# Two-layer attention with a two-phase expert FFN: routing one to three steps earlier, choice and block table cut into four pieces

## The chip, the cores and the metric

The kernel runs on one core of one Trainium2 chip. The metric is the device time of one execution in microseconds; the median of three runs before the change is 407.88 us (406.26 to 412.71).

## The reference

Four sequences of 512 tokens with 128 features (x) and four contexts of 77 rows go through two layers. All arithmetic is f32.

```
x = x + attention0(layernorm(x), ctx)        # 16 heads of 8, softmax over 77 keys, scores * tau + delta
x = x + V2(gelu(V1(U1 x') + b1) U2) + b2     # x' = layernorm(x), rank 32, 512 hidden
x = x + attention1(layernorm(x), ctx)
x' = layernorm(x)                            # expert FFN of layer 1
probs = softmax(x' @ gate.T)                 # 8 experts
top 2 experts per token, lower index first at a tie
y = sum over both: prob * (relu(x' w1[e] + b1[e]) w2[e] + b2[e])
x = x + y
```

## The kernel before, in words

**One schedule.** The attention of one sequence in one layer is a round: rounds 0 to 3 are layer 0, rounds 4 to 7 layer 1, batch b of layer 1 is round 4 + b. The list `SCHEDULE` (line 144) names all work in one order, and TensorE, VectorE and ScalarE each walk through it and issue their own part of every item; semaphores join them. So an item that one engine has to wait for holds up all that stands behind it on that engine. The list is `BEFORE_0`, the rounds of layer 0, `BETWEEN`, the rounds of layer 1 and `LATE`. GpSimd and SP (SyncE) have orders of their own, written out at lines 594 to 743.

**A round** has eight steps (r, p) of two heads each (`round_step`, line 70). A step does the scores of two heads (TensorE, L1196), their exponentials (ScalarE, L756), and one of the things beside them: products with the values (L1209), the transposes "nt" and "bt", the output product "o" (L1218) and the residual "resid" (VectorE, L923) of the round before, at steps that `ends_at` gives; for the round after, the query product "q" (L1310), its two halves "qh" and "ql", and sixteen items "a": a product (L1185) and a maximum on VectorE (L942), from which "mt" and "mx" make the row maxima that SP spreads. `BESIDE` and `ROUTE_AT` add items to single steps.

**Layer norm.** "stats" (VectorE, L890 and L893) takes mean and variance, GpSimd's `norm` the reciprocal root (L654 to L664) and, where ScalarE applies it, also a shift (L669, L673). "apply" is on VectorE (L902) for the norms in `ON_VECTOR`, else on ScalarE (L795). Norms 0 to 3 belong to attention 0, 4 to 7 to the FFN, 8 to 11 to attention 1, 12 to 15 to the experts. "tr" transposes the result for attention, "ftr" for the FFN, and "xt" copies it out of PSUM.

**FFN of layer 0**, per batch: "ftr", "fp" (product L1362, pstack on ScalarE L814, subtraction on VectorE L1003), "hidden" (four products L1373, four Gelu on ScalarE L821), "fq" (L1380, copy L1008), "fo" (L1388, sum L1013). Most of it lies in `BETWEEN`, beside the end of round 3 and the start of round 4.

**Routing of a batch:** "stats"; "tile 0" to "tile 3" (ScalarE, L841) write the normalised rows to xm; "transpose" (L1174, copy L847); "logits" (L1233, VectorE L1035 and L1036); "exp" (ScalarE L850); "choose" (VectorE, L1042 to L1061, twelve operations, most waiting for the one before: ranks, the two chosen, and the flag that "count" waits for); "count" (TensorE, L1243 and L1244); "place" (VectorE, L1070 to L1078): the rows' places. After it GpSimd's `scatter_rows` sends the 512 rows twice, in eight indirect DMAs (L648), to `sorted_rows` in HBM.

**Phases and blocks.** Batches 0 and 1 are phase 0, batches 2 and 3 phase 1. In a phase the rows stand sorted by expert, each expert padded to whole blocks of 128: 24 blocks a phase, 48 in all. The block table (`block_table`, L1086 to L1114, on one partition of VectorE) says for each block where its rows are and whose expert it is. `pad_experts` reads eight places (L476) and sends a block of zero rows for each (L477). Phase 0's even experts are padded by SP and its odd ones by ScalarE ("pads"), phase 1's all by SP, after its loads 0 to 23. SP then loads block n's rows (`load_block`, L583); the first load of a phase waits for pads, both batches' rows and the table (L579, L581, L582), and every load n for result n - 8 to be weighed.

**A block** (`block_at`): TensorE transposes the rows of block n + 1 (L1250), does the first product of block n (four blocks of L1257, eight records) and the second of block n - 1 (L1265). VectorE copies expert n's weights (L1124, after reading a register), the transposed rows of block n + 1 (L1119) and finishes block n - 2 (L1129, L1130), for which it waits until result n - 10 has left the same slot. ScalarE does the Relu (L862) and weighs (L854). GpSimd sends each result (`send_results`, L729) by an indirect DMA. SP reads the sums back, VectorE adds them ("combine", L1148 and L1150).

**The late order.** In `LATE` stand, after attention: the whole table of phase 0, the routing of batch 2 up to its choice and count, six products with zeros ("warm", L1281), "first rows" (block 0's rows), "place" of batch 2, block 0, and then the routing of batch 3 between blocks 0 to 6, "table 1" behind block 8.

## Time and profile before

| | before |
|---|---|
| median of three runs | 407.88 us |
| profiled execution | 406.39 us, of it span 404.6 us |
| TensorE products / weight loads busy | 304.1 us (75%) / 204.4 us (51%) |
| VectorE / ScalarE / GpSimd busy | 209.8 (52%) / 198.4 (49%) / 143.0 us (35%) |
| mean granted TensorE clock | 0.899 |

Times in the trace are microseconds from the span's start. A timeline row gives start, busy time, engine (PE is TensorE, DVE VectorE, ACT ScalarE, POOL GpSimd, SPq and ACTq queues that issue DMAs), the line of the kernel, the operation, output <- inputs, the count of merged instructions, and in brackets how long the engine idled before and who ended that. A granted clock of 1.00 is 2.4 GHz, 0.50 is 1.2 GHz; a stretch with both shows a value between.

### The profile page before, as it was taken

Reading aid. Unit: us, or ns where it says so; the run is one execution under the profiler, and the core shown is the slowest. Engines: PE = TensorE matmul, PEld = TensorE weight load, DVE = VectorE, ACT = ScalarE, POOL = GpSimd, SP = SyncE. Lnnn points to the kernel's source line nnn. Section 1 sums busy time; section 2 is a strip of 40 time slices with the busy share of each in tenths; the row PEclk is TensorE's granted clock in tenths of the full one; section 3 lists DMA queues with packets and bytes.
Section 4 is the critical chain, followed back from the end, with each engine's and each line's share of the span. In section 5 each row is a group of like instructions: output and inputs, shape, how many; then the busy total and the mean of one; then the engine's idle time right before and its main releaser. Section 6 shows DMA issues by size and latency. Waiting matters only on the chain.

```text
span 404.6 us, 7108 instructions
## 1 busy us (share of the span) xinstructions
PE 304.1 (75%) x1794; PEld 204.4 (51%) x1794; DVE 209.8 (52%) x732; ACT 198.4 (49%) x485; POOL 143.0 (35%) x189
## 2 busy tenths in 40 slices
PE   6888788888666664888877965569659976999960
PEld 3344354444243231535444433248559966998950
DVE  7676465736415455546555358433764533556522
ACT  7114665765543322385664833016336662766750
POOL 5670610403205103240010735335357541545450
PEclk9998999999986896699999798578978996999995
DMA  7323020169000211022000102211113232252314
GB/s 232 130 89 109 12 79 5 48 218 386 2 2 0 81 52 32 2 83 79 6 0 5 36 23 79 69 51 51 50 57 89 72 90 61 71 175 71 103 39 163
DMA packets 19698, 30.37 MB, mean 75 GB/s; under 512 B 4354, under 2 KB 12586, under 8 KB 19370
## 3 DMA queue, kind: packets, MB, share of 16 engines
q1 hardware_dynamic: 16490, 23.59, 17.6%
q0 software_dynamic: 2608, 5.67, 4.0%
q10 hardware_dynamic: 560, 0.65, 0.5%
q8 instruction: 16, 0.26, 0.3%
q14 instruction: 24, 0.20, 0.2%
HBM read 15.54 MB, written 8.91 MB: 60 GB/s over the span
## 4 chain that ended last, share of the span: by engine, by line
PE 53%; DVE 20%; issue 8%; ACT 7%; DMA 4%; POOL 4%; SPq 2%; DVEq 1%; ACTq 0%; POOLq 0%
PE mring L1257 9%; PE sc L1265 8%; PE nd L1209 7%; PE sc L1196 6%; PE mring L1185 5%; DVE maxima L942 4%; PE ring L1174 3%; DVE xn L902 3%; PE ring L1310 2%; PE sc L1281 2%; PE ring L1218 2%; PE ring L1325 2%; DVE ln_stats L890 2%; ACT probs L756 2%; POOL ln_pow L658 2%
## 5 line engine op out<-in xcount | busy, mean ns | idle before, releaser
L756 ACT ACTIVATE probs<-sc 77x512 f32<-77x512 f32 x128 | 68.3, 589 | 47.2 <-PE sc L1196 47.2
L862 ACT ACTIVATE probs<-mring,e_b 128x128 f32<-128x128 f32 x192 | 54.8, 368 | 65.3 <-PE mring L1257 65.3
L942 DVE TENSOR_REDUCE maxima<-mring 128x4 f32<-128x308 f32 x128 | 56.3, 474 | 44.1 <-PE mring L1185 40.9
L729 POOL DMA_INDIRECT results<-probs,goes_to x48 | 48.3, 1006 | 57.6 <-ACT probs L854 55.7
L1257 PE MATMUL mring<-xs,hid 128*128 128x128 f32 x384 | 55.8, 292 | 14.4 <-DVE hid L1124 14.2
L1257 PEld LDWEIGHTS mring<-xs,hid 128*128 128x128 f32 x384 | 50.7, 206 | 16.3 <-DVE hid L1124 16.2
L654 POOL TENSOR_SCALAR ln_var<-ln_mv 128x4 f32<-128x4 f32 x16 | 3.8, 241 | 152.5 <-DVE ln_mv L893 152.4
L1265 PE MATMUL sc<-w,probs 128*128 x384 | 55.0, 289 | 0.6 <-ACT probs L862 0.5
L1196 PE MATMUL sc<-qs,ka 128*77 128x512 f32 x128 | 49.8, 465 | 4.6 <-ACT probs L756 4.6
L1185 PE MATMUL mring<-ka,qs 128*128 128x308 f32 x128 | 42.7, 383 | 12.0 <-DVE maxima L942 10.4
L1265 PEld LDWEIGHTS sc<-w,probs 128*128 128x128 f32 x384 | 48.8, 199 | 2.4 <-issue 1.5
L1185 PEld LDWEIGHTS mring<-ka,qs 128*128 128x128 f32 x128 | 24.8, 199 | 34.8 <-DVE maxima L942 23.2
L648 POOL DMA_INDIRECT sorted_rows<-hid,slots x32 | 31.1, 972 | 22.6 <-DVE slots L1078 13.8
L1209 PE MATMUL nd<-probs,vm 128*32 128x512 f32 x256 | 36.0, 634 | 3.5 <-ACT nds L782 2.2
L1196 PEld LDWEIGHTS sc<-qs,ka 128*77 128x77 f32 x128 | 17.7, 155 | 23.2 <-ACT probs L756 19.2
L1119 DVE COPY xs<-sc 128x128 f32<-128x128 f32 x24 | 7.0, 290 | 33.1 <-PE sc L1250 33.1
L1124 DVE COPY hid<-w 128x512 f32 x48 | 21.0, 437 | 4.0 <-issue 2.1
L1281 PE MATMUL sc<-zeros 128*128 128x512 f32 x38 | 21.1, 695 | 1.5 <-DVE zeros L1152 1.5
L854 ACT ACTIVATE probs<-probs,hid 128x128 f32<-128x128 f32 x48 | 19.9, 415 | 1.6 <-DVE probs L1130 1.6
L1174 PE MATMUL ring<-ident,xn 128*128 128x128 f32 x48 | 8.5, 306 | 16.2 <-DVE xn L902 9.9
L1119 DVE COPY xs<-nd 128x128 f32<-128x128 f32 x24 | 7.0, 291 | 24.7 <-PE nd L1250 24.7
L1174 PEld LDWEIGHTS ring<-ident,xn 128*128 128x128 f32 x48 | 5.9, 153 | 19.5 <-DVE xn L902 12.5
(140 smaller groups left out, 424.3 us busy)
## 6 DMA issues: line engine op xcount, KB each, us to landing
qs<-qh SPq DMA_DIRECT2D x16, 256.0 KB, 2.4
w<-in_w SPq DMA_DIRECT2D x2, 2048.0 KB
hid<-sorted_rows SPq DMA_DIRECT2D x48, 72.0 KB, 1.9
qs<-ql SPq DMA_DIRECT2D x8, 256.0 KB, 2.4
probs<-results SPq DMA_DIRECT2D x4, 512.0 KB, 4.6
sorted_rows<-in_pad_rows SPq DMA_DIRECT2D x2, 576.0 KB
x<-in_x SPq DMA_DIRECT2D x4, 256.0 KB, 4.4
out<-x SPq DMA_DIRECT2D x4, 256.0 KB, 2.3
```

Of the source, the lines that this page charges most:

```text
L648: pool.indirect_dma_start(out=sorted_rows, out_offset=bass.IndirectOffsetOnAxis(ap=to, axis=0), in_=xm[:, b % 2, t], in_offset=None).then_ ...
L729: pool.indirect_dma_start(out=results, out_offset=bass.IndirectOffsetOnAxis(ap=goes_to[:, u:u + 1], axis=0), in_=ys[:, u], in_offset=None) ...
L756: nc.scalar.activation(probs[0:CTX, g % PROB_SLOTS], sc[0:CTX, g % SC_BANKS], ACT.Exp).then_inc(exp_done, 1)
L862: ins = nc.scalar.activation(ht[:, u % 2, i], mring[:, u % 2, 128 * i:128 * i + 128], ACT.Relu, bias=e_b1[:, bass.ds(e[u] * FF_BLOCKS + i, ...
L942: drains(nc.vector.tensor_reduce(maxima[:, r % 2, t, c::GROUPS], src, AX.X, ALU.max), "a", r, i)
L1174: ins = nc.tensor.transpose(bank(*u)[:, 128 * t:128 * t + 128], src[:, t], ident[:])
L1185: fills(nc.tensor.matmul(bank("a", r, i)[:, 0:PER_GROUP * CTX], qs[:, r % Q_SLOTS, c, 128 * t:128 * t + 128], ka[:, r % KA_SLOTS, c], star ...
L1196: nc.tensor.matmul(sc[0:CTX, g % SC_BANKS], ka[:, r % KA_SLOTS, c, CTX * j:CTX * j + CTX], qs[:, r % Q_SLOTS, c], start=True, stop=True).t ...
L1209: ins = nc.tensor.matmul(nd[32 * j:32 * j + 32], vm[:, b, c, j], probs[:, (HEADS * r + PER_GROUP * c + j) % PROB_SLOTS], start=(c % 2 == 0 ...
L1257: ins = nc.tensor.matmul(mring[:, u % 2, 128 * i:128 * i + 128], w1_own[:, u % 2, 128 * i:128 * i + 128], xs[:, u % 2], start=True, stop=True)
L1265: ins = nc.tensor.matmul(sc[:, u % 2, 0:DIM], ht[:, u % 2, i], w2[:, bass.ds(e * FF + i * DIM, DIM)], start=(i == 0), stop=(i == FF_BLOCKS ...
L1281: nc.tensor.matmul(sc[:, 0], zeros[:, 0:128], zeros[:], start=True, stop=True)
```

## The change

- **Between the layers:** `BETWEEN` has a new order. "hidden 0" comes ahead of the FFN items of batch 2, whose "ftr" moves in from step (3,7); "ot", "o" of round 3, "stats 9", "stats 10" and "ql 5" come earlier, "ql 4" later. Norm 10 is applied by VectorE.
- **Rounds:** `ROUTE_AT` begins at (5,6) for (6,0); each item of batch 0 and 1 stands one to three steps earlier. Round 5 ends round 4's output two steps earlier (`ends_at`). The first part of the table stands at (7,6).
- **Late:** "choose" and the table are four parts each ("choose 0" to "choose 3", "table p, 0" to "table p, 3"). Phase 0's table parts 1 to 3 lie between the last items of round 7; the choice, count and placing of batch 2 and all of batch 3's routing lie between blocks 0 to 12, phase 1's table between blocks 13 to 16. One warming product stands for six.
- **Table:** the running sum over eight experts is three additions of shifted rows, in place of seven of single elements; the rows need a zeroed margin, set at the start.
- **Pads:** phase 0's are all sent by SP; phase 1's after load 16.
- **GpSimd:** scatters of batch 2 alternate two to one with results 0 to 3, those of batch 3 two to two with results 4 to 11. Before, all eight of batch 2 went ahead of result 0, all eight of batch 3 between results 6 and 7.

The diff, without the lists that only move items:

```
-          (3, 4): [("fp", 1)], (3, 5): [("v", 1, 2)], (3, 6): [("stats", 6)], (3, 7): [("apply", 6), ("ftr", 2)],
+          (3, 4): [("fp", 1)], (3, 5): [("v", 1, 2)], (3, 6): [("stats", 6)], (3, 7): [("apply", 6)],
...
+          (7, 6): [("table", 0, 0)]}
-ROUTE_AT = {(6, 0): [("stats", 0)], (6, 1): [("tile 0", 0), ("tile 1", 0)], (6, 2): [("tile 2", 0)],
-            (6, 3): [("tile 3", 0)], (6, 4): [("transpose", 0)], (6, 5): [("logits", 0)], (6, 6): [("exp", 0), ("choose", 0)],
-            (6, 7): [("stats", 1), ("count", 0), ("place", 0)],
-            (7, 0): [("tile 0", 1)], (7, 1): [("tile 1", 1), ("tile 2", 1)], (7, 2): [("tile 3", 1)], (7, 3): [("transpose", 1)],
-            (7, 4): [("logits", 1)], (7, 5): [("exp", 1), ("choose", 1)], (7, 6): [("count", 1), ("stats", 2)],
-            (7, 7): [("place", 1)]}
-ON_VECTOR = (0, 1, 2, 4, 5, 6, 7, 8, 9)
+ROUTE_AT = {(5, 6): [("stats", 0)], (5, 7): [("tile 0", 0), ("tile 1", 0)], (6, 0): [("tile 2", 0), ("tile 3", 0)],
+            (6, 1): [("transpose", 0)], (6, 2): [("logits", 0)], (6, 3): [("exp", 0)],
+            (6, 5): [("stats", 1), ("choose", 0)], (6, 7): [("tile 0", 1), ("tile 1", 1)],
+            (7, 0): [("tile 2", 1), ("tile 3", 1), ("count", 0), ("place", 0)], (7, 1): [("transpose", 1)], (7, 2): [("logits", 1)],
+            (7, 3): [("exp", 1), ("choose", 1)], (7, 5): [("stats", 2), ("count", 1)], (7, 6): [("place", 1)]}
+ON_VECTOR = (0, 1, 2, 4, 5, 6, 7, 8, 9, 10)
...
+BETWEEN = [("values", 3, 3), ("evac", 3, 1), ("hidden", 0), ("nt", 3, 1), ("norm", 3, 1), ("ftr", 2), ("bt", 3), ("ot", 3),
+           ("fp", 2), ("hidden", 1), ("fq", 0), ("o", 3), ("resid", 3), ("fo", 0), ("stats", 8), ("stats", 7), ("hidden", 2),
+           ("fq", 1), ("apply", 8), ("tr", 4), ("xt", 4), ("q", 4), ("qh", 4), ("fo", 1), ("apply", 7), ("ql", 4), ("ftr", 3),
+           ("stats", 9), ("fp", 3), ("fq", 2), ("hidden", 3), ("apply", 9), ("fo", 2), ("tr", 5), ("xt", 5), ("q", 5), ("qh", 5),
+           *tiles_of(4, range(4)), ("stats", 10), ("fq", 3), *tiles_of(4, range(4, 8)), ("fo", 3), ("exp table",),
+           *tiles_of(4, range(8, 12)), ("ql", 5), *tiles_of(4, range(12, 16)), ("apply", 10), ("mt", 4), ("mx", 4),
+           ("tr", 6), ("xt", 6), ("v", 1, 3), *tiles_of(5, range(6))]
-    return (4, 5, 5) if r % BATCH >= BATCH - 2 else (5, 6, 7)
+    return (4, 5, 5) if r % BATCH >= BATCH - 2 or r > BATCH else (5, 6, 7)
-PHASES, RESULTS_AT = 2, 36
+PHASES, PADS_AT, RESULTS_AT = 2, 17, 36
...
+LATE = [("values", LAST, 3), ("evac", LAST, 1), *tiles_routed(B2, 0, 1, 2, 3),
+        ("nt", LAST, 1), ("norm", LAST, 1), ("table", 0, 1), ("bt", LAST), ("ot", LAST), ("route", "transpose", B2),
+        ("o", LAST), ("route", "logits", B2), ("table", 0, 2), ("resid", LAST), ("route", "stats", B3), ("route", "exp", B2),
+        ("warm", 1), ("table", 0, 3), ("first rows",), *blocks(0), ("route", "choose 0", B2), ("route", "choose 1", B2),
+        *blocks(1), ("route", "choose 2", B2), ("route", "choose 3", B2), *blocks(2), ("route", "count", B2),
+        *tiles_routed(B3, 0, 1), *blocks(3), ("route", "place", B2), *tiles_routed(B3, 2, 3), *blocks(4),
+        ("route", "transpose", B3), *blocks(5), ("route", "logits", B3), *blocks(6), ("route", "exp", B3),
+        *blocks(7), ("route", "choose 0", B3), *blocks(8), ("route", "choose 1", B3), *blocks(9), ("route", "choose 2", B3),
+        *blocks(10), ("route", "choose 3", B3), *blocks(11), ("route", "count", B3), *blocks(12), ("route", "place", B3),
+        *blocks(13), ("table", 1, 0), *blocks(14), ("table", 1, 1), *blocks(15), ("table", 1, 2), *blocks(16), ("table", 1, 3),
+        *blocks(*range(17, 40)),
...
-            pad_experts(sp, 0, range(0, EXPERTS, 2))
-            for n in range(PHASE_BLOCKS):
+            pad_experts(sp, 0, range(EXPERTS))
+            for n in range(PADS_AT):
                 load_block(n)
             pad_experts(sp, 1, range(EXPERTS))
-            for n in range(PHASE_BLOCKS, RESULTS_AT):
+            for n in range(PADS_AT, RESULTS_AT):
                 load_block(n)
...
-            scatter_rows(2)
-            for n in range(7):
-                send_results(n)
-            scatter_rows(3)
-            for n in range(7, BLOCKS):
+            for t in range(TILES):
+                scatter_rows(2, t)
+                send_results(t)
+            for t in range(TILES):
+                scatter_rows(3, t)
+                send_results(TILES + 2 * t)
+                send_results(TILES + 2 * t + 1)
+            for n in range(3 * TILES, BLOCKS):
                 send_results(n)
...
-                for e in range(1, EXPERTS):
-                    chained(V.tensor_tensor(blk_end[:, e:e + 1], blk_end[:, e:e + 1], blk_end[:, e - 1:e], ALU.add))
+                elif part == 1:
+                    dve.wait_ge(ends_zero, 1)
+                    chained(V.tensor_reduce(blk_end[:, 0, EXPERTS:], blk_cmp[:], AX.X, ALU.add))
+                    for i, back in enumerate((1, 2, 4)):
+                        chained(V.tensor_tensor(blk_end[:, i + 1, EXPERTS:], blk_end[:, i, EXPERTS:],
+                                                blk_end[:, i, EXPERTS - back:2 * EXPERTS - back], ALU.add))
...
+            nc.vector.memset(blk_end[:], 0.0).then_inc(ends_zero, 1)
```

"choose 0" makes the probabilities, "choose 1" the two comparisons, "choose 2" the tie rule, "choose 3" rank, chosen and flag. Part 0 of the table writes the pads' places and compares counts, part 1 sums, part 2 finds each block's expert, part 3 packs experts and rows.

## Rows read from the trace of the kernel before

**Rows 1.** The page: the span, and the shares of the chain that ended last.
```profile
span 404.6 us, 7108 instructions
...
PE 53%; DVE 20%; issue 8%; ACT 7%; DMA 4%; POOL 4%; SPq 2%; DVEq 1%; ACTq 0%; POOLq 0%
```

**Rows 2.** Busy time by stretch: us, engines' busy (count), granted clock, DMA share, GB/s.
```profile
220.00:224.00 4.00, 2.62 (x8) 1.64 (x8) 3.65 (x22) 1.05 (x2) 1.26 (x2) 0.56 0.02 4
...
262.00:266.00 4.00, 3.60 (x10) 1.43 (x8) 0.43 (x3) 0.00 (x0) 0.00 (x0) 1.00 0.29 74
...
270.00:276.00 6.00, 6.00 (x34) 6.00 (x33) 0.88 (x3) 3.98 (x13) 4.47 (x6) 0.57 0.14 49
...
284.00:290.00 6.00, 3.63 (x33) 3.63 (x34) 3.84 (x18) 1.56 (x6) 1.65 (x2) 1.00 0.11 35
```

**Rows 3.** Timeline between the layers, TensorE and VectorE.
```profile
126.05 1.12 PE L1174 MATMUL ring<-ident,xn 128*128 128x128 f32 x4 [2.66 <-DVE xn L902]
...
137.33 0.69 DVE L1003 TENSOR_TENSOR pstack<-ring,pstack 32x512 fp32r<-32x512 f32 x1 [3.87 <-ACT pstack L814]
...
155.59 0.74 DVE L949 SCALAR_TENSOR_TENSOR ql<-ring,bqs,qh 128x512 fp32r<-128x512 f32 x1
...
156.25 0.86 DVE L890 BATCH_NORM_STATS2 ln_stats<-x 128x6 f32<-128x128 f32 x4
...
161.55 1.12 PE L1174 MATMUL ring<-ident,xn 128*128 128x128 f32 x4 [4.80 <-ACT xn L795]
```

**Rows 4.** Timeline of rounds 6 and 7, ScalarE and TensorE.
```profile
206.20 0.88 ACT L841 ACTIVATE hid<-x,ln_shift,ln_rstd 128x128 f32<-128x128 f32 x2 [2.37 <-POOL ln_shift L673]
...
221.38 0.61 PE L1243 MATMUL ring<-chosen,before 128*128 128x32 f32 x2 [2.22 <-issue]
...
239.13 0.41 PE L1243 MATMUL ring<-chosen,before 128*128 128x32 f32 x2 [3.47 <-DVE chosen L1058]
```

**Rows 5.** Timeline of VectorE: placing of batch 1, table's end, choice of batch 2.
```profile
243.20 0.76 DVE L1070 TENSOR_TENSOR offset<-ring,offset 128x8 f32<-128x8 f32 x4
...
245.11 0.17 DVE L1078 CAST slots<-slot_f 128x8 int32<-128x8 f32 x1
...
251.89 0.17 DVE L1114 CAST blk_row<-blk_f 1x24 int32<-1x24 f32 x1
...
254.44 0.19 DVE L1042 TENSOR_REDUCE rsum<-expl 128x4 f32<-128x32 f32 x1 [0.29 <-ACT expl L850]
...
257.66 0.19 DVE L1061 TENSOR_TENSOR hid<-second_at,chosen 128x32 f32<-128x32 f32 x1
```

**Rows 6.** Timeline from the end of attention to block 0, VectorE and TensorE.
```profile
246.10 0.42 DVE L914 TENSOR_TENSOR otok<-ring,rden 128x256 f32<-128x256 f32 x1
...
268.78 0.64 DVE L1124 COPY hid<-w 128x512 f32 x1 [0.95 <-issue]
...
269.47 2.07 PE L1257 MATMUL mring<-xs,hid 128*128 128x128 f32 x8 [3.86 <-DVE hid L1124]
```

**Rows 7.** Chain of waits (start, us, what) at the pads; VectorE's timeline behind it.
```profile
322.47 0.27 SPq L476
...
332.36 2.24 DMA sorted_rows<-in_pad_rows
...
337.73 0.29 DVE L1119 COPY xs<-sc 128x128 f32<-128x128 f32 x1 [7.00 <-PE sc L1250]
```

**Rows 8.** Timeline at GpSimd's scatters, blocks 24 and 40; results' median time to landing.
```profile
307.15 0.96 POOL L648 DMA_INDIRECT sorted_rows<-hid,slots  x1 [0.31 <-issue]
...
340.57 1.06 PE L1257 MATMUL mring<-xs,hid 128*128 128x128 f32 x8
...
371.06 0.68 DVE L1148 TENSOR_TENSOR x<-x,probs 128x512 f32<-128x512 f32 x1
...
373.07 1.16 PE L1257 MATMUL mring<-xs,hid 128*128 128x128 f32 x8 [0.68 <-DVE hid L1124]
...
results<-probs,goes_to POOLq DMA_INDIRECT x48, 2.2
```

More of the change, by code:

```diff
@@ L115, with tiles_routed @@
 B2, B3, LAST = BATCH - 2, BATCH - 1, ROUNDS - 1
[L116 removed]
+PHASES, PADS_AT, RESULTS_AT = 2, 17, 36
 def blocks(*which):
     return [("block", n) for n in which]
[L123 to L129 removed]
+def tiles_routed(b, *tiles):
+    return [("route", "tile %d" % t, b) for t in tiles]
+LATE = [("values", LAST, 3), ("evac", LAST, 1), *tiles_routed(B2, 0, 1, 2, 3),
[9 more added lines that the diff above has]
+        *blocks(*range(17, 40)),
         ("combine", 0), *blocks(40, 41, 42), ("combine", 1), *blocks(*range(43, 48)), ("last blocks",),
@@ L1037, in route @@
                 elif stage == "choose":
+                    for part in CHOOSE_PARTS:
+                        route(part, b)
+                elif stage == "choose 0":
                     dve.wait_ge(exp_logit, b + 1)
@@ L1048, in route @@
                     chained(V.tensor_tensor(equal[:], other, own, ALU.is_equal))
+                elif stage == "choose 2":
                     flat = lambda t: t[:].rearrange("p t a b -> p t (a b)")
```

83 lines of the change are left out of this document (38 added, 45 removed).

## The prediction, made before the changed kernel was built or run

> **What bounds the kernel now.** I read the page first [rows 1]: the chain that ended last is on TensorE for 53% and on VectorE for 20% of the span, with 8% in which nothing visible was waited for. So no engine is full; what counts is who is waited for in each stage. Then I read the table by stage [rows 2], then the timeline around each place the change touches: between the layers [rows 3], in the rounds [rows 4], the routing and the table on VectorE [rows 5], the way into block 0 [rows 6], the pads before block 24 [rows 7], the blocks [rows 8]. Four things are to be seen. Between the layers TensorE waits for single normalisations, at worst 4.80 us for one that ScalarE applies [rows 3]. In rounds 6 and 7 it waits 2.22 and 3.47 us for the choice of experts, since logits, exp, choice and count stand in neighbouring steps, and ScalarE once 2.37 us for a shift [rows 4]. From the end of attention, N = 246.10 + 0.42 = 246.52, to the first product of block 0 at 269.47 lie 22.95 us with hardly a product that counts [rows 6]. And the eight pads of phase 1 are issued one by one and hold back row block 24: VectorE waits 7.00 us [rows 7].
>
> The sum goes against the profiled execution: 406.39 us, span 404.6 and 1.8 around it. The median shown, 407.88, stands 1.5 above. A difference under 2% can't be told from none here.
>
> **Between the layers.** The FFN order: "hidden 0" goes ahead of "fp 2" and "ftr 2", so ScalarE need not copy pstack before the first Gelu (about 1 us), and "ot", "o" of round 3 come ahead of the second Gelu group; TensorE's wait of 2.66 for the layer-1 normalisation of batch 0 ends on that chain [rows 3]; I take 2 us. "stats 9" moves into VectorE's wait of 3.87 us before the pstack subtraction [rows 3]: its 1.1 us and the norm behind it no longer follow that wait; 1 us, as "fq 2" is late next. "apply 10" goes from ScalarE (four copies behind two more GpSimd steps) to VectorE, with its statistics taken twelve maxima earlier: the 4.80 us wait goes, but VectorE's queue before "mt 4" grows by the statistics (0.86 and some 0.3) and "ql 5" (0.74) [rows 3], and the four applications follow ahead of "tr 6"; 4.80 - 1.9 = 2.9 us, and TensorE, at 1.2 GHz after that wait, gets a little more. Together -6 us; between -8 (all of it, with the clock) and +1 (VectorE's queue paid and the waits moved on).
>
> **Rounds 5 to 7.** All routing of batches 0 and 1 moves up one to three steps, and "resid" of round 4 to step 5 of round 5. Steps last (239.13 - 221.38 - 3.47) / 7 = 2.04 us [rows 4]. The choice takes 257.85 - 254.44 = 3.4 us, placing 245.28 - 243.20 = 2.1 [rows 5]. After the change "choose 0" stands at (6,5) and its count at (7,0), three steps or 6 us on, "choose 1" at (7,3), its count at (7,5): both choices are over when the count comes. The tile of batch 1 comes two steps after its statistics. So 2.22 + 3.47 + 2.37 = 8.1 us of waits lose their reason. TensorE's granted clock was 0.56 in 220 to 224 [rows 2], just behind the first of them, which is 1.2 GHz; some 3 us more go with it. What takes their place: VectorE gets residual, statistics (1.1) and choice (3.4) in one piece at (6,5), and statistics, placing and the first table part at (7,5) and (7,6); whoever needs "norm" or "resid" behind them waits. GpSimd's queue has the norm of batch 2 before the scatter of batch 1 as now. Of the 11 us I take 7; bounds 0 and -11.
>
> **From N to block 0.** Choice and count of batch 2, "place", and five of six warming products leave this stretch. Do the warm ones matter? Behind them the clock was 1.00 (262 to 266), yet block 0 waited for VectorE, and 270 to 276 ran at 0.57 [rows 2]: their gain was lost already, so their going costs nothing. What is late next is the pads: GpSimd's rows of batch 1 go out in eight steps of 0.96 + 0.31 = 1.27 us [rows 8], about 10 us, and so do the pads, now all eight on SP (four were ScalarE's). From SP reading the first pad's place to VectorE copying the transposed row block 24 it took 337.73 - 322.47 = 15.3 us [rows 7]. The places become known at the end of "place 1", which ended at 245.28 [rows 5], 1.2 us before N, and now stands one step sooner: about N - 3. So VectorE copies rows 0 at N + 12.6, with 0.3 for the first read. Then come, as now, the expert's register and its weights, 0.95 + 0.64, and the copy's own 0.3 [rows 6, 7]: block 0 at N + 14.5 for N + 22.95. The table's last part is no later: it took 252.06 - 246.52 = 5.5 us in one piece [rows 5], and with logits, residual and statistics between its parts it ends about N + 9. I take -8; bounds -9 and -2 (scatter, pads and table in each other's way). The Trainium skill says, in "DMA: Bandwidth & Descriptors", "Issuing engines are not separate DMA queues", that starting DMAs on several engines only saves the sequencer's issue time. By that rule the four pads moved to SP cost four issues and nothing in transfer, which is what this term holds; if a second queue had also halved the transfer, the term would be about 2 us smaller.
>
> **Blocks 0 to 24.** Now 340.57 - 269.47 = 71.1 us. A block at full clock takes (373.07 - 340.57 - 0.68) / 16 = 1.99 us; two adds of 0.68 on VectorE between blocks cost TensorE 0.68 [rows 8], so a piece up to 0.7 us is hidden and a longer one costs its length less 0.7. 24 blocks are 47.7. After the change: slow clock in the first blocks 2.2, as now; choice 0 and 1 of batch 2 (1.45) cost 0.75, 2 and 3 (2.2) 1.5, the two placings 1.4 each, the last quarter of batch 3's choice (1.2) 0.5, the other quarters nothing; transposes, logits and counts on TensorE, tiles on ScalarE 2.1. Block 13 starts at 36. Its pads: known 0.9 us later, after "table 1,0"; SP needs 332.36 - 322.47 = 9.9 us for eight, and the load of row block 17 no longer waits the 2.24 that the last one takes to land: 15.3 - 2.2 = 13.1 to VectorE's copy [rows 7]. That makes 14.0 us from block 13 to block 16 for 6, so 8.0 lost, and table parts 1 and 2 lie under it. "table 1,3" (2.0) and a slow clock after that gap 3.2. GpSimd: result 4 waits for the placing of batch 3 and two scatters; it is issued 0.3 + 2.54 after it and lands 0.96 + 0.3 + 2.2 on [rows 8], some 6 us behind the placing where "finish 12" wants it after 2.5; mostly under the wait for rows 17, 0.5. Sum 47.7 + 2.2 + 0.75 + 1.5 + 2.8 + 0.5 + 2.1 + 8.0 + 3.2 + 0.5 = 69.3, so about -2; bounds -6 (rows 17 hidden by other waits) and +6 (GpSimd at 2.54 us per block from 12 to 20). Block 24's wait of 7.00 us goes: its pads and table are long there. From block 24 on nothing changes, 64 us. The table's new memset, ahead of the zeros that TensorE's first products wait for, costs 0.1 (between 0 and 0.5).
>
> **Sum.** -6 - 7 - 8 - 2 + 0.1 = -22.9, so 383.5 for the profiled execution; a median may stand up to 1.5 higher, and I put it at 384.
>
> **Rivals.** A: the edits in the rounds and between the layers only move waits, as VectorE's queue is longer in both. For it: the maxima already run at VectorE's pace there; against it: its waits of 3.87 us and the choices' places. The first two terms 0: 384 + 13 = 397. B: phase 0 gives back: rows 17 and result 4 late, in turn. For it: the same eight issues of 9.9 us now stand four blocks behind the placing; against: they no longer wait to land. 384 + 8 = 392. A and B together: 405. C: it doesn't shorten the way to block 0, as four pads more on SP take what the shorter VectorE chain gives: 384 + 6 = 390. D, slower: the many small gaps leave TensorE at 1.2 GHz through the blocks. A block then takes twice its 1.99 us: 24 of them 96 for 69, +27, so 411. It turns slower than before from 12 such blocks beyond the forecast, by over 2% from 16. For it 270 to 276; against it 284 to 290, with 3.63 us busy of 6 and the clock at 1.00 [rows 2]. The Trainium skill ("TensorE: Matmul & The Clock Gate", "A second HAM failure mode: psum-queue depth-cycling") tells of a kernel whose frequent small pauses let the clock go back and forth between its levels; by that, D is what would happen. The trace bears it out only after waits of over 4 us.
>
> **How the numbers follow.** Forecast 0.50, A 0.17, B 0.13, C 0.09, A and B 0.07, D 0.04. Faster by over 2% is below 399.7: 0.50 + 0.17 + 0.13 + 0.09 less 0.01 for A's edge = 0.88. Same: A and B, that edge and half of D: 0.09. Slower 0.03. The range: down to 375, where the lower bounds of the second and fourth term meet (4 us each); up to 399, over A, leaving out A with B and D: 1 in 10 above, 1 in 10 below.
>
> **What would show it.** Right: no wait of TensorE for the count in rounds 6 and 7; the transposition of round 6 ("tr 6") waiting under 2 us; block 0 about 14.5 us after N; a wait for row block 17, none for 24; block 24 about 69 us after block 0. Wrong: "resid" or "norm" late behind a choice; SP's first load over 14 us after N; the clock at 1.2 GHz in blocks 4 to 15; results piling up on GpSimd.

## The result: 373.2 us for 409.4, below the range

The changed kernel took 373.2 us (median; 369.75 to 375.88), the kernel before beside it 409.4; the ratio is 0.9111, 95% interval 0.8996 to 0.9226. Measured again with more rounds: 373.4 us and 0.9133 [0.9086, 0.9179]. The forecast was 384 us and its range began at 375, so the direction held, in every stretch below, and the size did not: the profiled executions differ by 406.39 - 373.3 = 33.1 us where 22.9 were forecast. One of the changed kernel's four executions, that of 375.88 us, was in a slower state of the chip and is left out of the ratio.

The page of the changed kernel, its span and the shares of its chain, to be held against [rows 1]:

```profile
span 371.0 us, 7082 instructions
...
PE 57%; DVE 18%; issue 7%; ACT 6%; SPq 5%; DMA 4%; POOL 2%; DVEq 1%; ACTq 0%; POOLq 0%
```

TensorE's share of the chain rose from 53 to 57%, that of the issuing queue of SP from 2 to 5%: the pads are on the path twice now. Cut at five landmarks of the two timelines (start of round 4's scores; N, the end of the last normalisation; the first products of blocks 0 and 24), the span went so:

| stretch | before | after | gain | forecast |
|---|---|---|---|---|
| start to round 4 | 166.0 | 155.0 | 11.0 | 6 |
| round 4 to N | 80.5 | 72.5 | 8.0 | 7 |
| N to block 0 | 22.95 | 13.8 | 9.1 | 8 |
| blocks 0 to 24 | 71.1 | 66.2 | 4.9 | 2 |
| block 24 to the end | 64.0 | 63.5 | 0.5 | 0 |

Timeline between the layers, TensorE, after the change; the last three rows are the transposition of batches 0, 1 and 2 of layer 1:

```profile
105.47 0.93 PE L1396 MATMUL sc<-pstack,v1s 96*128 96x512 f32 x3 [0.92 <-ACT nds L795]
...
108.07 0.63 PE L1197 MATMUL ring<-ident,otok 128*128 128x128 f32 x4 [0.57 <-DVE otok L925]
...
109.58 1.10 PE L1385 MATMUL ring<-xt,u 128*128 128x512 f32 x2 [0.88 <-ACT xt L821]
...
112.53 1.16 PE L1241 MATMUL ring<-wo,ot 128*128 128x128 f32 x8
...
119.61 0.92 PE L1197 MATMUL ring<-ident,xn 128*128 128x128 f32 x4 [3.11 <-DVE xn L913]
...
134.90 0.60 PE L1197 MATMUL ring<-ident,xn 128*128 128x128 f32 x4
...
150.28 1.11 PE L1197 MATMUL ring<-ident,xn 128*128 128x128 f32 x4
```

The same stretch of the kernel before, rows that the prediction had not used:

```profile
105.93 0.66 PE L1174 MATMUL ring<-ident,xn 128*128 128x128 f32 x4 [1.93 <-DVE xn L902]
...
111.06 0.62 PE L1174 MATMUL ring<-ident,otok 128*128 128x128 f32 x4 [0.96 <-DVE otok L914]
113.14 1.06 PE L1380 MATMUL mring<-hid,u 128*32 128x512 f32 x8 [1.46 <-ACT hid L821]
...
117.64 1.68 PE L1218 MATMUL ring<-wo,ot 128*128 128x128 f32 x8 [2.30 <-ACT ot L788]
```

Batch 0's transposition starts at 119.61 for 126.05 [rows 3]: 6.4 us sooner, though the wait in front of it is *longer*, 3.11 for 2.66. The gain lies ahead of it: four waits of 1.93, 0.96, 1.46 and 2.30 us became none, 0.57, none and none, while two new ones stand there, 0.92 ahead of "hidden 0" and 0.88 at "fp 2", so 4.3 us of waiting are gone in all. The rest is in part the clock, as the eight output products take 1.16 us for 1.68. Batch 2's is 11.3 us sooner, 150.28 for 161.55, with no wait.

Rounds 6 and 7 and the way to block 0, after the change (TensorE, ScalarE, VectorE):

```profile
191.67 0.88 ACT L852 ACTIVATE hid<-x,ln_shift,ln_rstd 128x128 f32<-128x128 f32 x2 [2.38 <-POOL ln_shift L683]
...
204.29 0.69 DVE L934 TENSOR_TENSOR x<-ring,xb 128x512 f32<-128x512 f32 x1 [3.04 <-PE ring L1241]
...
206.09 0.15 DVE L1055 TENSOR_REDUCE rsum<-expl 128x4 f32<-128x32 f32 x1
...
208.52 0.88 ACT L852 ACTIVATE hid<-x,ln_shift,ln_rstd 128x128 f32<-128x128 f32 x2 [1.54 <-POOL ln_shift L683]
...
209.34 0.38 PE L1266 MATMUL ring<-chosen,before 128*128 128x32 f32 x2 [1.50 <-issue]
...
219.95 0.41 PE L1266 MATMUL ring<-chosen,before 128*128 128x32 f32 x2
...
227.04 0.42 DVE L925 TENSOR_TENSOR otok<-ring,rden 128x256 f32<-128x256 f32 x1
...
239.68 0.29 DVE L1141 COPY xs<-sc 128x128 f32<-128x128 f32 x1 [3.50 <-PE sc L1273]
```

Of the three waits of [rows 4], 3.47 is gone, 2.22 is 1.50, and ScalarE's 2.37 for the shift is still 2.38 (191.67, batch 0's first tile; the row at 208.52 is batch 1's). VectorE copies rows 0 at N + 12.2 (239.68 - 227.46; forecast 12.6).

The chain of waits (start, us, what) into block 0 and through row block 17, after the change:

```profile
234.29 2.13 DMA sorted_rows<-in_pad_rows
237.14 1.91 DMA hid<-sorted_rows
241.28 2.08 PE mring L1280 x8
...
271.68 0.99 PE sc L1288 x8
288.17 1.82 DMA hid<-sorted_rows
290.50 1.71 PE mring L1280 x8
```

and VectorE's and TensorE's timeline there; block 24 starts at 307.52 without a wait:

```profile
281.10 0.15 DVE L1151 CAST goes_to<-hid 128x1 uint32 x1 [2.21 <-DMA results<-probs,goes_to]
...
290.03 0.48 PE L1273 MATMUL nd<-ident,hid 128*128 128x128 f32 x1 [3.78 <-DMA hid<-sorted_rows]
```

Block 13 came 35.1 us after block 0 (forecast 36), block 16 13.9 after block 13 (forecast 14.0).

### The profile page after: what moved, and what is told of

Same layout as the page of the kernel before. It is cut to its first block, busy times and chain, and to the rows that moved or that the text cites. A ratio compares the mean times of both kernels' runs of the same rounds, so it can differ in the third digit from the quotient of the medians.

```text
span 371.0 us, 7082 instructions
## 1 busy us (share of the span) xinstructions
PE 293.3 (79%) x1784; PEld 199.4 (54%) x1784; DVE 208.4 (56%) x729; ACT 196.7 (53%) x481; POOL 142.0 (38%) x187
## 4 chain that ended last, share of the span: by engine, by line
PE 57%; DVE 18%; issue 7%; ACT 6%; SPq 5%; DMA 4%; POOL 2%; DVEq 1%; ACTq 0%; POOLq 0%
PE mring L1280 11%; PE sc L1288 10%; PE nd L1232 7%; PE sc L1219 6%; PE mring L1208 5%; DVE maxima L953 5%; PE ring L1197 3%; SPq L487 2%; PE ring L1333 2%; PE sc L1304 2%; DVE xn L913 2%; SPq L486 2%; PE ring L1241 2%; ACT probs L769 2%; PE ring L1348 2%
## 5 line engine op out<-in xcount | busy, mean ns | idle before, releaser
L1280 PE MATMUL mring<-xs,hid 128*128 128x128 f32 x384 | 54.9, 289 | 9.1 <-DVE hid L1146 9.1
L739 POOL DMA_INDIRECT results<-probs,goes_to x48 | 47.5, 990 | 32.8 <-ACT probs L865 26.4
L1280 PEld LDWEIGHTS mring<-xs,hid 128*128 128x128 f32 x384 | 49.5, 201 | 11.7 <-DVE hid L1146 11.6
L658 POOL DMA_INDIRECT sorted_rows<-hid,slots x32 | 31.3, 978 | 36.8 <-DVE slots L1094 28.0
L1232 PE MATMUL nd<-probs,vm 128*32 128x512 f32 x256 | 34.1, 603 | 3.6 <-ACT nds L795 2.8
L1141 DVE COPY xs<-sc 128x128 f32<-128x128 f32 x24 | 7.0, 291 | 22.9 <-PE sc L1273 22.8
L1304 PE MATMUL sc<-zeros 128*128 128x512 f32 x28 | 16.2, 709 | 1.5 <-DVE zeros L1175 1.5
L650 POOL CAST ka<-ks 32x308 fp32r<-32x308 f32 x28 | 12.6, 451 | 7.2 <-PE sc L1219 4.1
```

The costliest lines, as they stand in the source:

```text
L658: pool.indirect_dma_start(out=sorted_rows, out_offset=bass.IndirectOffsetOnAxis(ap=to, axis=0), in_=xm[:, b % 2, t], in_offset=None).then_ ...
L739: pool.indirect_dma_start(out=results, out_offset=bass.IndirectOffsetOnAxis(ap=goes_to[:, u:u + 1], axis=0), in_=ys[:, u], in_offset=None) ...
L1232: ins = nc.tensor.matmul(nd[32 * j:32 * j + 32], vm[:, b, c, j], probs[:, (HEADS * r + PER_GROUP * c + j) % PROB_SLOTS], start=(c % 2 == 0 ...
L1280: ins = nc.tensor.matmul(mring[:, u % 2, 128 * i:128 * i + 128], w1_own[:, u % 2, 128 * i:128 * i + 128], xs[:, u % 2], start=True, stop=True)
L1304: nc.tensor.matmul(sc[:, 0], zeros[:, 0:128], zeros[:], start=True, stop=True)
```

## The experiments

Each kernel is the changed one with the edit shown, on the chip beside the kernel before. The difference stated is (its ratio - 0.9133) x 409.5 us; each ratio has an interval of 0.003 to 0.005 either way, so a difference under about 2.5 us isn't told from none by times. Stretches come from one profiled execution; of kernels equal up to there, round 4 to N repeated within 71.9 and 73.4, blocks 0 to 24 within 65.8 and 67.0, block 24 on within 63.5 and 64.3. Round 4's start did not: it lay between 151.8 and 156.0.

**The changed kernel again.** No edit.

> The changed kernel itself, beside the ones that follow, on the same chip. Both theories: 373 to 374 us, a ratio of 0.911 to 0.914 to the kernel before, with the landmarks of its first profile within 1.5 us: way to block 0 at 13.8, blocks 0 to 24 at 66.2, block 24 on at 63.5.

Measured: 373.4 us, 0.9133. Way to block 0 13.80, blocks 0 to 24 66.51, from there 63.87.

### Between the layers

**All of it back.** `BETWEEN`, "ftr 2" and norm 10 as before.

```
-BETWEEN = [("values", 3, 3), ("evac", 3, 1), ("hidden", 0), ("nt", 3, 1), ...
+BETWEEN = [("values", 3, 3), ("evac", 3, 1), ("fp", 2), ("hidden", 0), ("nt", 3, 1), ...
-          ... (3, 7): [("apply", 6)],
+          ... (3, 7): [("apply", 6), ("ftr", 2)],
-ON_VECTOR = (0, 1, 2, 4, 5, 6, 7, 8, 9, 10)
+ON_VECTOR = (0, 1, 2, 4, 5, 6, 7, 8, 9)
```

> The changed kernel with the order between the layers, the place of 'ftr 2' at step (3,7) and ScalarE's norm 10 as before. Theory 1 (from the two traces: first scores of round 4 at 166.00 before and 154.97 after): this part alone is worth 11 us, so 11 us slower than the changed kernel, about 384, and the first scores of round 4 back at 165 to 166. Rival (the prediction's size): the part is worth 6 us and the other 5 came from elsewhere, so about 379 and the first scores near 160.

Measured: 385.95 us, 0.9401 [0.9357, 0.9444], +11.0 us. Round 4 starts at 167.15. The forecast had given this part 6.

**Only "ftr 2" back** at step (3,7).

```
-           ... ("norm", 3, 1), ("ftr", 2), ("bt", 3), ...
+           ... ("norm", 3, 1), ("bt", 3), ...
-          ... (3, 7): [("apply", 6)],
+          ... (3, 7): [("apply", 6), ("ftr", 2)],
```

> The changed kernel with 'ftr 2' alone back at step (3,7). Theory 1: TensorE waits there for the normalisation of batch 2 again, some 1.9 us, and does the transposes, 0.4, ahead of the last values product: 2 to 3 us slower. Rival (the prediction, which gave this move nothing): no difference, as the wait of 'fp 2' takes its place.

Measured: 376.68 us, 0.921 [0.9161, 0.9259], +3.2, little more than the times can tell. The wait is back, and "hidden 0" is behind it (timeline of TensorE):

```profile
106.28 0.66 PE L1197 MATMUL ring<-ident,xn 128*128 128x128 f32 x4 [1.94 <-DVE xn L913]
...
108.85 0.93 PE L1396 MATMUL sc<-pstack,v1s 96*128 96x512 f32 x3 [0.92 <-ACT nds L795]
```

**Only norm 10 back** on ScalarE, its statistics behind "mx 4".

```
-           *tiles_of(4, range(4)), ("stats", 10), ("fq", 3), ...
-           ... ("ql", 5), *tiles_of(4, range(12, 16)), ("apply", 10), ("mt", 4), ("mx", 4),
+           ... ("mt", 4), ("mx", 4), ("ql", 5), ("stats", 10), ("apply", 10),
-ON_VECTOR = (..., 9, 10)
+ON_VECTOR = (..., 9)
```

> The changed kernel with norm 10 applied by ScalarE again, and its statistics and 'ql 5' behind 'mt 4' as before. Theory 1 (from the traces: the transposes of round 6 gained 11.3, those of round 5 7.35): 4 us slower, and TensorE waits 4.8 us again ahead of the transposes of round 6. Rival (the prediction's term): 2.9 us. Second rival: 0 to 1 us, because the first scores of round 4 wait for the row maxima and not for those transposes.

Measured: 376.97 us, 0.9189 [0.9157, 0.9222], +2.3; forecast 2.9. The times alone don't tell this from none; the trace shows that TensorE waits as in [rows 3] again:

```profile
152.68 1.12 PE L1197 MATMUL ring<-ident,xn 128*128 128x128 f32 x4 [4.80 <-ACT xn L808]
```

**Only the first part back** (order up to "apply 8", "ftr 2" included).

```
-BETWEEN = [("values", 3, 3), ("evac", 3, 1), ("hidden", 0), ("nt", 3, 1), ("norm", 3, 1), ("ftr", 2), ("bt", 3), ("ot", 3),
-           ("fp", 2), ("hidden", 1), ("fq", 0), ("o", 3), ("resid", 3), ...
+BETWEEN = [("values", 3, 3), ("evac", 3, 1), ("fp", 2), ("hidden", 0), ("nt", 3, 1), ("norm", 3, 1), ("bt", 3), ("fq", 0),
+           ("hidden", 1), ("ot", 3), ("o", 3), ("resid", 3), ...
```

> The first part of the order between the layers as before, up to the normalisation of layer 1's batch 0 (hidden 0 behind fp 2, ftr 2 at step (3,7), ot and o of round 3 behind hidden 1); the second part (stats 9, stats 10, ql 5, norm 10 on VectorE) stays new. Theory 1: the term forecast at 2 us for this half is the one that was too small, as the wait at ftr 2 is paid once and every later item follows it: +6 to +7 us of the 11 to 12 that the whole order is worth, 380 us. Rival: the halves are worth what was forecast for each (2 us and 4 us) and the rest comes from their meeting: +2 us, and the whole is more than the parts.

Measured: 381.01 us, 0.929 [0.9244, 0.9336], +6.4, where the forecast had 2. Its timeline has the old waits and batch 0's transposition at 126.65:

```profile
113.70 1.06 PE L1403 MATMUL mring<-hid,u 128*32 128x512 f32 x8 [1.46 <-ACT hid L834]
...
118.19 1.71 PE L1241 MATMUL ring<-wo,ot 128*128 128x128 f32 x8 [2.31 <-ACT ot L801]
...
126.65 0.66 PE L1197 MATMUL ring<-ident,xn 128*128 128x128 f32 x4 [2.70 <-DVE xn L913]
```

**Only "stats 9" and "ql 4" back.**

```
-           ... ("fo", 1), ("apply", 7), ("ql", 4), ("ftr", 3),
-           ("stats", 9), ("fp", 3), ("fq", 2), ...
+           ... ("ql", 4), ("fo", 1), ("apply", 7), ("ftr", 3),
+           ("fp", 3), ("stats", 9), ("fq", 2), ...
```

> Between the layers only "stats 9" goes back behind "fp 3" and "ql 4" back ahead of "fo 1". The forecast gave this move 1 us of its 6. Theory 1: 1 to 2 us, as the statistics of batch 1's norm wait again for the pstack subtraction and its normalisation is late by their length. Rival: nothing, since the normalisation of batch 1 waits for VectorE's other work by now: within 0.5 us of the changed kernel.

Measured: 374.43 us, 0.9139 [0.9096, 0.9182], +0.2: the rival. Batch 1's transposition waits 1.12 us again, at 135.80, yet batch 2's is at 151.11 with no wait: the maxima between the two take it up. What was forecast at 1 us is none that can be measured.

First part 6.4, norm 10 2.3 and these 0.2 make 8.9 of the 11.0. The intervals allow the rest, and no run says where it lies.

### The rounds

**Routing of batches 0 and 1, the end of round 5 and the first table part back.**

```
-ROUTE_AT = {(5, 6): [("stats", 0)], (5, 7): [("tile 0", 0), ("tile 1", 0)], ...
+ROUTE_AT = {(6, 0): [("stats", 0)], (6, 1): [("tile 0", 0), ("tile 1", 0)], ...
-          (7, 6): [("table", 0, 0)]}
-    return (4, 5, 5) if r % BATCH >= BATCH - 2 or r > BATCH else (5, 6, 7)
+    return (4, 5, 5) if r % BATCH >= BATCH - 2 else (5, 6, 7)
-        ("nt", LAST, 1), ("norm", LAST, 1), ("table", 0, 1), ...
+        ("nt", LAST, 1), ("norm", LAST, 1), ("table", 0, 0), ("table", 0, 1), ...
```

> The changed kernel with the places of the routing of batches 0 to 2 in rounds 5 to 7, and the ends of rounds, as before; the first part of the table stands at the head of the late part. Theory 1: the rounds are worth 8 to 9 us (from the first scores of round 4 to the end of attention 80.5 before, 72.5 after), and as the pads' places come later, block 0 loses up to 3 more: 8 to 12 us slower. Rival (waits only moved): under 3 us slower.

Measured: 386.8 us, 0.9438 [0.9395, 0.9481], +12.5. Round 4 to N takes 81.9 (9.4 more), N to block 0 17.1 (3.3 more, as placing and table start later), blocks 0 to 24 67.5. Both waits for a count are back as they were:

```profile
209.94 0.61 PE L1266 MATMUL ring<-chosen,before 128*128 128x32 f32 x2 [2.22 <-issue]
...
227.70 0.64 PE L1266 MATMUL ring<-chosen,before 128*128 128x32 f32 x2 [3.48 <-DVE chosen L1074]
```

**The choice of batch 0 sooner,** ahead of the residual and the statistics of batch 1.

```
-            (6, 5): [("stats", 1), ("choose", 0)],
+            (6, 4): [("choose", 0)], (6, 5): [("stats", 1)],
```

> The choice of batch 0 moves from step (6,5), where it stands behind round 5's residual and batch 1's statistics, to (6,4). VectorE is idle for 3.0 us ahead of that residual. Theory 1: the choice fits into that idle time, the 1.50 us wait for the count of batch 0 goes, and the residual is late by less than 1 us: -1 to -1.5 us from round 4 to the end of attention, less than the times can tell, but seen in the trace. Rival: the residual is late by the 3.4 us of the choice less what was idle, the statistics of batch 1 and its tiles behind it, and ScalarE's wait for the shift takes the place: 0 to +1 us.

Measured: 373.64 us, 0.9135 [0.9102, 0.9168], 0 by the times; round 4 to N 71.8 for 72.5. The trace settles why the 1.50 us had stayed: VectorE stood idle for 3.04 us ahead of the residual at 204.29, and the choice stood behind it. Now the choice fills that time and the residual waits for nothing (DVE), the count doesn't wait (PE), and ScalarE's wait for batch 1's shift stays (1.54 before this edit):

```profile
199.30 0.17 DVE L1055 TENSOR_REDUCE rsum<-expl 128x4 f32<-128x32 f32 x1
...
202.61 0.68 DVE L934 TENSOR_TENSOR x<-ring,xb 128x512 f32<-128x512 f32 x1
...
205.81 0.30 PE L1266 MATMUL ring<-chosen,before 128*128 128x32 f32 x2
...
206.55 0.88 ACT L852 ACTIVATE hid<-x,ln_shift,ln_rstd 128x128 f32<-128x128 f32 x2 [1.43 <-POOL ln_shift L683]
```

### The way to block 0

**Six warming products.**

```
-        ("warm", 1), ("table", 0, 3), ...
+        ("warm", 6), ("table", 0, 3), ...
```

> Six warming products in place of one. The forecast said that they do nothing: within 0.5 us of the changed kernel. Rival 1: block 0 starts at the full clock and the first blocks are 1 to 2 us shorter. Rival 2: the products stand ahead of the first rows on TensorE and make block 0 up to 1 us late.

Measured: 372.67 us, 0.9104 [0.906, 0.9149], -1.2, not told from none. In both kernels block 0's first eight products take 2.08 us, where eight take 1.06 at full clock [rows 8], so they start at the low clock with six as with one; rival 2 is out too, as block 0 stands at N + 13.7.

**Phase 0's odd pads on ScalarE's queue.**

```
-            pad_experts(sp, 0, range(EXPERTS))
+            pad_experts(sp, 0, range(0, EXPERTS, 2))
...
+        ("pads",), ("o", LAST), ("route", "logits", B2), ...
+                elif kind == "pads":
+                    pad_experts(act, 0, range(1, EXPERTS, 2))
```

> ScalarE issues phase 0's odd pads again, behind its copy of batch 2's transposed rows; SP issues the even ones. Theory 1: load 0 waits for eight pads issued one after the other by SP, some 1.2 us each; with four on each queue SP is through 4 to 5 us sooner and block 0 comes 1 to 3 us sooner, until the table or the scatter of batch 1 is what it waits for. Rival: ScalarE's queue is late by four issues, so that exp and the tiles of batch 2 are late, or the scatter binds already: 0 us, or up to +2.

Measured: 373.69 us, 0.9135 [0.9092, 0.9178], 0; N to block 0 14.0. The issues did not come beside each other (timeline of the queues): ScalarE's four begin where SP's four end.

```profile
221.95 4.57 SPq L487 DMA_DIRECT2D sorted_rows<-in_pad_rows  x4
...
226.46 5.50 ACTq L487 DMA_DIRECT2D sorted_rows<-in_pad_rows  x4
```

From first to last the eight take 10.0 us, for one row of 9.65 in the changed kernel, because ScalarE reaches "pads" only at N + 2.1. So the run says that four pads more on SP cost block 0 nothing, and doesn't say what pads sent sooner would give. For that there are the waits of SP between 225 and 242. With this edit:

```profile
SPq L589 <- DMA sorted_rows<-hid,slots: 6.3, 1, 6.3
SPq L591 <- DMA sorted_rows<-in_pad_rows: 0.5, 1, 0.5
```

and in the changed kernel:

```profile
SPq L589 <- DMA sorted_rows<-hid,slots: 1.1, 1, 1.1
SPq L590 <- DVE blk_row L1136: 0.2, 1, 0.2
SPq L591 <- DMA sorted_rows<-in_pad_rows: 0.2, 1, 0.2
```

The first of each is the scatter of batch 1 on GpSimd. In the changed kernel load 0 waits for it too, and only 0.2 us each for table and pads behind it. So pads and scatter end nearly together, and pads sent sooner would give 0.4 us at most, an estimate from these rows; neither that nor a shorter scatter was run. On the Trainium skill's rule cited in the prediction ("DMA: Bandwidth & Descriptors", "Issuing engines are not separate DMA queues"): no run here shows it, as the two queues issued one after the other.

**Batch 2's choice, count and place ahead of block 0.**

```
-        ("warm", 1), ("table", 0, 3), ("first rows",), *blocks(0), ("route", "choose 0", B2), ("route", "choose 1", B2),
...
+        ("table", 0, 3), ("route", "choose", B2), ("route", "count", B2), ("warm", 1), ("first rows",), ("route", "place", B2),
+        *blocks(0, 1, 2), ...
```

> Choice, count and place of batch 2 go ahead of block 0 again, as before the change; all the rest stays new. Theory 1: rows 0 come at N + 12 whatever VectorE does; its 5.5 us more end near N + 15, so block 0 is 2 to 3 us later, the blocks 0 to 4 some 3 us shorter, and the scatter of batch 2 is out of the way of results 0 to 3: within 1 us in all, the move of this batch's choice is worth little. Rival: the choice is on the path to block 0 in full and the blocks give nothing back, as they run at the low clock there: +4 to +6 us.

Measured: 377.63 us, 0.9195 [0.9152, 0.9238], +2.5, between the theories: block 0 is 5.2 us later (N + 18.95), as in the rival. Of that 2.8 us come ahead of VectorE's copy of rows 0 (N + 15.0 for 12.2), because TensorE has rows 0 behind the count and behind the warming product, which this edit moved too; from its start at 241.25 to the transposition of rows 0 at 243.09 pass 1.8 us (timeline of TensorE). The other 2.3 come behind it, where "place" stands ahead of the weights:

```profile
240.37 0.64 PE L1265 MATMUL ring<-chosen,before 128*128 128x32 f32 x2 [8.41 <-DVE chosen L1073]
...
241.25 2.05 PE L1303 MATMUL sc<-zeros 128*128 128x512 f32 x2
```

Blocks 0 to 24 give back 2.4 (64.1 for 66.5). So of the 5 us that this move gains ahead of block 0 half is paid back in the blocks.

### Blocks 0 to 24

**Batch 3's choice and phase 1's table each in one piece.**

```
-        *blocks(7), ("route", "choose 0", B3), *blocks(8), ("route", "choose 1", B3), *blocks(9), ...
+        *blocks(7), ("route", "choose", B3), *blocks(8, 9, 10, 11), ...
-        *blocks(13), ("table", 1, 0), *blocks(14), ("table", 1, 1), ...
+        *blocks(13), ("table", 1, 0), ("table", 1, 1), ("table", 1, 2), ("table", 1, 3), *blocks(14, 15, 16),
```

> The choice of batch 3 in one piece between blocks 7 and 8, and phase 1's table in one piece between blocks 13 and 14; nothing else moves. Forecast's rule (a piece up to 0.7 us is hidden, a longer one costs its length less 0.7): the choice costs 2.7 for 0.5, the table 4.6 for 1.3 that shows beside the wait for row block 17, which hides the rest: +2 to +3 us. Rival: every piece waits for VectorE's place in each block anyway, and the wait for row block 17, set by SP's pads, hides both: within 1 us.

Measured: 377.01 us, 0.9209 [0.9163, 0.9255], +3.1. All of it ahead of block 13 (38.2 us from block 0 for 35.3); from block 13 to 24 31.0 for 31.3. The forecast's rule says 2.2 for the choice (2.7 whole, 0.5 in pieces); 2.9 came, some of it the low clock behind the wait (timeline of TensorE, where 1.43 us for five products is that clock):

```profile
265.97 1.43 PE L1279 MATMUL mring<-xs,hid 128*128 128x128 f32 x5 [3.55 <-DVE hid L1145]
```

and the table costs nothing in one piece or in four, as it lies under the wait for row block 17.

**Phase 1's pads in pairs between loads.**

```
-            for n in range(PADS_AT):
+            for n in range(19):
                 load_block(n)
-            pad_experts(sp, 1, range(EXPERTS))
-            for n in range(PADS_AT, RESULTS_AT):
+            for i in range(4):
+                pad_experts(sp, 1, range(2 * i, 2 * i + 2))
+                load_block(19 + i)
+            for n in range(23, RESULTS_AT):
                 load_block(n)
```

> SP sends phase 1's pads two at a time, with loads 19 to 22 behind each pair, in place of eight behind load 16. Theory 1: TensorE waits 3.8 us for the rows of block 17 because load 17 stands behind eight issues of some 1.3 us; with the pads spread in pairs behind load 18, each pair is 2.6 us on a queue that owes one load every 2.4 us, the wait goes, the low clock behind it too, and blocks 13 to 24 are 4 to 7 us shorter; end at 367 to 370 us. Rival: the loads there are late for something else (a load waits for the result eight blocks back, and a result for its slot), or the pairs make waits of 1 to 1.5 us at blocks 19 to 22 and load 24 late; then the sum is within 1.5 us of the changed kernel.

Measured: 367.66 us, 0.8978 [0.8929, 0.9027], -6.3; blocks 0 to 24 62.0 for 66.5. By this stretch the eight pads behind load 16 cost 4.5 us or more. What is left is the wait for result 4 (VectorE):

```profile
279.47 0.15 DVE L1153 CAST goes_to<-hid 128x1 uint32 x1 [2.22 <-DMA results<-probs,goes_to]
```

**Results 4 to 7 ahead of batch 3's scatters,** alone and with the pads in pairs.

```
+            for n in range(TILES, 2 * TILES):
+                send_results(n)
             for t in range(TILES):
                 scatter_rows(3, t)
-                send_results(TILES + 2 * t)
-                send_results(TILES + 2 * t + 1)
+                send_results(2 * TILES + t)
```

> GpSimd sends results 4 to 7 ahead of batch 3's first scatter, and then each further scatter pair takes turns with one result. Theory 1: VectorE's 2.2 us wait for result 4 (two pairs of scatters stand ahead of it in GpSimd's queue) goes, block 15 comes some 2 us earlier, but the wait for block 17's rows behind SP's pads swallows it: 0 to -1 us in all. Rival: the 2.2 us are on the path of their own: -2 us. The other way, scatters that end later make load 24 late: TensorE would wait at block 24, +1 to +3 us.

Measured: 373.56 us, 0.9132 [0.9093, 0.9172], 0. Without the wait for the result TensorE waits 7.41 us for row block 17 in place of 3.78: the queue of SP sets that time, not what comes ahead.

> Both edits: pads in pairs between loads 19 to 22, and results 4 to 7 ahead of batch 3's scatters. Theory 1: with the pads no longer in the way the result's wait counts too, so the two together give more than their sum alone: -6 to -9 us, 365 to 368 us. Rival: the blocks from 13 to 24 are then held by a third thing (scatters that end too late for load 24, or the table's parts on VectorE), and the two together give no more than the pads alone.

Measured: 366.24 us, 0.8934 [0.8889, 0.898], -8.1; blocks 0 to 24 59.1. With the pads out of the way the result's wait counts, as expected: the stretch is 2.9 us shorter than with the pads alone, while the times, 1.8 apart, don't tell the two.

**No alternation on GpSimd,** alone and with the pads in pairs: results 0 to 3, eight scatters, results 4 to 11, eight scatters.

```
-            for t in range(TILES):
-                scatter_rows(2, t)
-                send_results(t)
+            for n in range(TILES):
+                send_results(n)
+            scatter_rows(2)
+            for n in range(TILES, 12):
+                send_results(n)
+            scatter_rows(3)
```

> GpSimd's order without alternation: results 0 to 3, the eight scatters of batch 2, results 4 to 11, the eight of batch 3. The schedule stays new. Theory 1: no result waits for a scatter, as the rows of the block 17 and of block 24 are set by SP and by the placing; the 2.2 us wait for result 4 goes but is swallowed by the wait for row block 17: within 1 us of the changed kernel. The alternation has no part in the gain. Rival: the scatters of batch 2 start later by four results and the choice of batch 3 waits for them, or result 12 is late: +2 us or more.

Measured: 374.55 us, 0.912 [0.9083, 0.9157], -0.5, blocks 0 to 24 66.8 for 66.5: the alternation has no part in the gain that shows.

> The same order of GpSimd with phase 1's pads in pairs between loads 19 to 22. Theory 1: as fast as the kernel with pads in pairs and results 4 to 7 ahead, 365 to 367 us, a ratio of 0.891 to 0.897, since no result or row is waited for there and only the table's parts on VectorE remain. Rival: result 12 behind eight scatters or load 24 behind the last pads is late: 369 us or more.

Measured: 366.04 us, 0.8932 [0.8891, 0.8973], -8.2, as with the alternation. From 275 to 287 (us, busy time of PE, PEld, DVE, ACT, POOL, then the granted clock, the DMA share and GB/s) the clock is full, where the changed kernel had 0.61 from 282 to 290:

```profile
275.00:287.00 12.00, 10.23 (x81) 9.31 (x82) 8.93 (x41) 5.79 (x21) 8.83 (x10) 1.00 0.36 111
```

**With the choice of batch 0 sooner as well** (both edits above together).

> The same move on top of phase 1's pads in pairs and the scatters together. Theory 1: the gains add, as they lie in different stretches: 364 to 366 us, a ratio of 0.887 to 0.893. Rival: no more than the pads and scatters alone, 366 us.

Measured: 365.34 us (362.9 to 367.09), 0.8909 [0.8869, 0.8948], the fastest seen and 2.5% under the changed kernel. Whether the last edit has a part in it isn't told; nearly all of it is the pads and the scatters.

## Why the prediction missed

**Between the layers, forecast -6 [-8, +1], measured -11: the step that failed.** Its first half was put at 2 us and is worth 6.4. Two things were wrong in it. The wait of 1.93 us at "ftr 2" was not counted; moving "ftr 2" out of (3,7) is worth 3.2 alone, as this wait stood ahead of "hidden 0" and of everything that follows. And the wait of 2.66 us in front of batch 0's transposition was read as the measure of what an earlier start can give. It isn't: that row names the last to come, and says nothing of how late the whole chain behind it runs. The wait grew to 3.11 while its item came 6.4 us sooner. For the same reason "-8, all of it" was no bound: 11 came. The range's lower end of 375 was added up from the bounds of the second and fourth term alone and left this term no room. Norm 10 was right in kind, and near in size (2.9 forecast, 2.3 measured); "stats 9" was not worth its 1 us. With 11 for 6 the sum would have been 378.5, inside the old range. The rest of the miss, down to 373.3, is the other terms, all on the same side; the largest is 2.9 us in the blocks.

**Rounds, -7 [-11, 0], measured -8.0 (9.4 by undoing it).** The size held; the reasons held in part. I wrote that 8.1 us of waits lose their reason: 3.47 went, 2.22 shrank by 0.7, and 2.37 stayed. The choice of batch 0 wasn't over when its count came: I counted steps from where the item is listed, and VectorE comes to it only behind a residual that it waits 3.04 us for. The 2.37 was misread: I took it to go because the tiles of batch 1 come two steps after their statistics, but the row is batch 0's, whose first tile stands one step behind them before and after the change. Batch 1's wait was 0.62 us in the kernel before and is 1.54. How the 8.0 us came about, the whole stretch shows, before and after (columns as in [rows 2]):

```profile
166.00:246.52 80.52, 65.05 (x355) 32.81 (x353) 42.74 (x147) 49.14 (x101) 18.91 (x31) 0.92 0.08 29
```

```profile
154.97:227.46 72.49, 61.80 (x355) 32.14 (x353) 43.42 (x149) 49.09 (x101) 20.46 (x33) 0.96 0.10 35
```

TensorE is busy 3.2 us less for the same 355 products, at a higher clock, as forecast (some 3 us); around the first count the clock was 1.00 (209 to 213) where it had been 0.56 [rows 2]. It is idle 4.8 us less, 10.7 for 15.5, most of it the 3.47 and the 0.7.

**N to block 0, -8 [-9, -2], measured -9.1.** 13.8 us for the 14.5 worked out, by the chain that was named: pads, load, copy of rows 0. What I left open is that the scatter of batch 1 ends with the pads: SP waits 1.1 us for it behind its last pad. Of the gain, some 5 are what the run with batch 2's choice, count and place ahead of block 0 undoes (half of it paid back in the blocks, and 1.8 of it the warming product behind the count) and 3.3 the earlier placing and table. The five warming products less cost and gave nothing that shows, as written. The four pads moved to SP took nothing: 13.8 us for 14.0 with ScalarE's four. Rival C (a way not shortened) is out.

**Blocks 0 to 24, -2 [-6, +6], measured -4.9.** 69.3 was worked out, 66.2 came. To block 16 the sum was 0.7 us too high in 49.7. The part mis-sized is from 16 to 24, where I added 3.2 for the last table part and the clock and 0.5 for the result to the 15.9 of eight blocks: 17.2 measured, so 1.3 for these 3.7. The rule for pieces held roughly on its one test, 2.9 us for 2.2. The wait for row block 17 is there and that for 24 is gone. Rival B (phase 0 gives back) has its mechanism and not its price: the pads cost 4.5 us or more there, within the 8.0 that I had counted in, and the blocks still gain.

**The other rivals.** A is out: undoing the two parts costs 11.0 and 12.5 us. D did not come: the clock was 1.00 in 256 to 262, with 5.14 us busy of 6, through short waits, and fell only behind the long ones, at block 0 and row block 17:

```profile
241.00:247.00 6.00, 5.72 (x29) 5.36 (x30) 4.55 (x18) 2.27 (x8) 0.00 (x0) 0.57 0.24 61
...
256.00:262.00 6.00, 5.14 (x46) 4.92 (x45) 2.19 (x11) 3.08 (x12) 4.77 (x5) 1.00 0.28 87
...
282.00:290.00 8.00, 3.21 (x16) 2.91 (x16) 2.74 (x11) 1.49 (x6) 6.13 (x7) 0.61 0.35 111
```

The Trainium skill's case of frequent small pauses ("TensorE: Matmul & The Clock Gate", "A second HAM failure mode: psum-queue depth-cycling") is not borne out for these blocks, with 1.00 from 256 to 262. What the prediction sets beside it, that the trace has the low clock only after waits of over 4 us, was wrong by its own rows: in the kernel before, the clock was 0.56 in 220 to 224, behind a wait of 2.22 us [rows 2, 4]. In the changed kernel it is low behind one of 3.78.

## To carry to other kernels

A wait in front of an item says who came last, not how much sooner the item can be: add up the waits along the whole chain that leads to it, from the first that the reorder takes away, and take that sum, with what the clock adds, for what the gain may reach. In forecasting a range, let every term use its own bounds. In a list that several engines walk, an item's time is its place behind what its engine waits for; look for idle time ahead of it, and put work that is ready there. Where two things hold the same place, taking the one that ends first measures as nothing until the other is gone: results first alone gave 0, and with the pads in pairs another 2.9 us of the blocks' stretch.
